# Key/value bias row by matmul, a pack split in two, deviations on ScalarE, the last router tile by tile: an eight-core decoder kernel

## The chip, the cores and the metric

The kernel runs on all eight cores of one Trainium2 chip. Each core takes 4 of the 32 batch entries and exchanges nothing with the others. A core has TensorE (matmuls, 128x128, into PSUM), VectorE (DVE), ScalarE (ACT, activation functions), GpSimd (POOL), and SyncE (SP), whose queue issues most transfers; ScalarE can issue some too. Each engine runs its own program in order and waits on semaphores. The metric is the time in microseconds of the slowest core.

## The reference, cut to what matters

Two decoder layers over x (32x64x128) with a context of the same shape, norms without gain or bias behind each part:

```python
x = _layernorm(x + _L0_attn_ref(x, ...))        # A: linear attention, phi = elu + 1
x = _layernorm(x + _L0_xattn_ref(x, ctx, ...))  # B: attention on the context, 16 heads of 8
x = _layernorm(x + _L0_ffn_ref(x, ...))         # C: 2 shared and 4 routed experts, 2 best of 4
x = _layernorm(x + _L1_attn_ref(x, ...))        # D: causal self-attention with rotary positions
x = _layernorm(x + _L1_xattn_ref(ctx, x, ...))  # E: context attention, relative bias, key mask
x = _layernorm(x + _L1_ffn_ref(x, ...))         # F: one expert of 8, weighted by its softmax

def _layernorm(x, axis=-1, eps=1e-05):
    m = jnp.mean(x, axis=axis, keepdims=True)
    v = jnp.var(x, axis=axis, keepdims=True)
    return (x - m) / jnp.sqrt(v + eps)
```

In A, with `qkv = x @ W_qkv + b_qkv`, a state `kv = sum over s of phi(k) v` and the sum of phi(k) are formed per batch entry and head, and the output is `phi(q) @ kv / (phi(q) @ sum)`. In F the weight is `probs[:, 7]` of `softmax(x @ Wr.T)`, and only expert 7 is computed.

## The kernel before, in words

A core has 256 tokens in two tiles of 128 (t = 0, 1), each of two batch entries. Activations stand twice: tokens on partitions (for norms and softmax), and turned, features on partitions (`xT`, for projections). All is float32; a program matmul of float32 is two instructions in the trace. The order of work is written out by hand, one block per engine, with counting semaphores; nothing is scheduled.

The norms are numbered 0 (behind A) to 5 (behind F). Of each tile VectorE takes statistics (`stats`, `mean_var`) and adds eps (`var_eps`, L858 or L873), GpSimd raises it to the power -0.5 (`rstd`, L1071), VectorE normalizes (`x_new`, L877), TensorE turns the tile (L349), ScalarE copies it out of PSUM (`xT`, L677).

The start: SP's queue issues the turned x, the key/value bias row replicated to all partitions (`bkv`), the rest of pack A, the context, pack B (578 KB, all weights of B and the key and value weights of E), x, the mask, the small rows, and then the experts' weights. ScalarE's queue issues the first part of pack A. TensorE runs fillers (L292, matmuls on nothing, which stand in gaps all through the kernel), the key/value and query projections (L302, L304), the state matmuls (L312), the context projection of B (L327, L330), and only then the output matmuls of A (L319) and the context projection of E. VectorE adds `bkv` (L792), forms phi (L796), masks the state (L810, L812), and does heads, residual (`y_A`, L838) and norm 0. ScalarE takes exp and relu of the biased keys, then copies the projected context (`kT_B`, values, masked keys, `kT_E`). GpSimd makes constants (L1076 to L1083, three of which need pack B) and masks half of B's keys (L1103) before the powers of norm 0.

Layers B, D and E share `attention_body`: softmax over scores, probabilities turned and applied, output projection, norm. In B TensorE and ScalarE also compute the relative bias of E between these steps (L342, L667). In D the masks, projections and scores of E are put between D's last steps. F first computes the router of both tiles (L952 to L956) with the exponential as a power of e on GpSimd (L1088), because ScalarE then holds the table for Gelu.

## Time and profile before

| | us |
|---|---|
| median of 3 runs (lowest to highest) | 104.04 (103.96 to 104.54) |
| the profiled execution | 103.94 |
| its span, core 1, the slowest | 102.2 |
| spans of the cores 0 to 7 | 98.5, 102.2, 101.4, 98.1, 99.2, 102.0, 101.9, 99.1 |
| busy on core 1: TensorE, VectorE, ScalarE, GpSimd | 85.1, 49.5, 46.2, 25.4 |

The span runs from the first to the last instruction of a core. Times in the rows are microseconds from its start, unless ns is said. "PEld" is TensorE's weight load, "SPq" the queue of SP. A busy share is no bound by itself: the engines hand work to each other in a chain, and what counts is who is waited for.

### The profile page before, as it was taken

Reading aid. Unit: us, or ns where it says so; the run is one execution under the profiler, and the core shown is the slowest. Engines: PE = TensorE matmul, PEld = TensorE weight load, DVE = VectorE, ACT = ScalarE, POOL = GpSimd, SP = SyncE. Lnnn points to the kernel's source line nnn. Section 1 sums busy time; section 2 is a strip of 40 time slices with the busy share of each in tenths; the row PEclk is TensorE's granted clock in tenths of the full one; section 3 lists DMA queues with packets and bytes.
Section 4 is the critical chain, followed back from the end, with each engine's and each line's share of the span. In section 5 each row is a group of like instructions: output and inputs, shape, how many; then the busy total and the mean of one; then the engine's idle time right before and its main releaser. Section 6 shows DMA issues by size and latency. Waiting matters only on the chain.

```text
span 102.2 us, 1931 instructions; the slowest of 8 cores (98.1 to 102.2 us)
## 1 busy us (share of the span) xinstructions
PE 85.1 (83%) x733; PEld 61.4 (60%) x733; DVE 49.5 (48%) x165; ACT 46.2 (45%) x109; POOL 25.4 (25%) x39
## 2 busy tenths in 40 slices
PE   6934099999899999999999998759999979979700
PEld 2513075333788889999999875228855348837600
DVE  0106409629826159212022659998251795441271
ACT  5006019734851875775554022658412258355200
POOL 7201037440002200180000213992031000034630
PEclk9995555999999999999999999999999999999996
DMA  2989999999000000000000000000000000000001
GB/s 47 116 108 293 319 338 329 343 278 235 36 0 6 0 0 0 3 6 0 0 0 0 0 0 0 6 0 0 0 6 0 0 0 0 0 6 0 0 0 55
DMA packets 2735, 6.46 MB, mean 63 GB/s; under 512 B 291, under 2 KB 1445, under 8 KB 2726
## 3 DMA queue, kind: packets, MB, share of 16 engines
q1 hardware_dynamic: 2582, 6.14, 22.5%
q10 hardware_dynamic: 144, 0.20, 0.6%
q8 instruction: 6, 0.10, 0.4%
q14 instruction: 3, 0.02, 0.1%
HBM read 6.21 MB, written 0.13 MB: 62 GB/s over the span
## 4 chain that ended last, share of the span: by engine, by line
PE 52%; DVE 22%; DMA 10%; POOL 5%; ACT 4%; issue 3%; SPq 2%; POOLq 1%
PE ps_s L529 10%; DMA pb<-in_pack_b 10%; PE ps_m L436 7%; PE ps_s L549 5%; DVE shifted L911 4%; DVE row_max L904 4%; PE ps_t L427 4%; PE ps_m L549 3%; POOL g_exp L1088 3%; PE ps_s L358 3%; DVE k_heads_D L897 3%; PE ps_s L292 2%; POOL rstd L1071 2%; DVE x_new L877 2%; PE ps_s L413 2%
## 5 line engine op out<-in xcount | busy, mean ns | idle before, releaser
L1071 POOL TENSOR_TENSOR rstd<-var_eps,minus_half 128x1 f32<-128x1 f32 x12 | 6.6, 552 | 45.8 <-DVE var_eps L858 31.2
L753 ACT ACTIVATE shifted<-ps_s,pc 128x256 f32<-128x256 f32 x28 | 13.0, 474 | 8.7 <-PE ps_s L529 8.7
L529 PE MATMUL ps_s<-xT,w_ff 128*128 128x256 f32 x56 | 15.9, 384 | 0.0
L904 DVE TENSOR_REDUCE row_max<-ps_s 128x8 f32<-128x512 f32 x12 | 8.0, 684 | 4.8 <-PE ps_s L413 4.7
L292 PE MATMUL ps_s<-nothing 128*128 128x512 bf16 x27 | 9.4, 449 | 0.9 <-POOL nothing L1124 0.9
L698 ACT ACTIVATE probs<-shifted 128x512 f32<-128x512 f32 x12 | 7.3, 630 | 4.9 <-DVE shifted L911 4.9
L529 PEld LDWEIGHTS ps_s<-xT,w_ff 128*128 128x128 f32 x56 | 8.8, 191 | 0.5 <-ACT shifted L753 0.3
L427 PE MATMUL ps_t<-pa,probs 128*128 128x128 f32 x48 | 7.3, 285 | 2.1 <-ACT probs L698 2.1
L427 PEld LDWEIGHTS ps_t<-pa,probs 128*128 128x128 f32 x48 | 5.0, 140 | 6.0 <-ACT probs L698 4.0
L911 DVE TENSOR_TENSOR shifted<-ps_s,row_max 128x512 f32<-128x512 f32 x12 | 8.0, 686 | 0.2
L549 PEld LDWEIGHTS ps_s<-w_ff,shifted 128*128 128x128 f32 x48 | 7.2, 191 | 0.6
L703 ACT COPY probsT<-ps_t 128x512 f32<-128x512 f32 x12 | 6.7, 585 | 1.5 <-PE ps_t L427 1.3
L549 PE MATMUL ps_s<-w_ff,shifted 128*128 128x128 f32 x48 | 7.3, 274 | 0.0
L413 PE MATMUL ps_s<-k_heads_B,qT 64*64 64x512 f32 x32 | 6.0, 608 | 0.0
L549 PEld LDWEIGHTS ps_m<-w_ff,shifted 128*128 128x128 f32 x32 | 4.8, 191 | 0.4
L1121 POOL TENSOR_TENSOR rel_lo<-probs,rel_hi 128x512 fp32r<-128x512 f32 x2 | 2.5, 1269 | 9.6 <-ACT rel_hi L673 9.6
L292 PEld LDWEIGHTS ps_s<-nothing 128*128 128x128 bf16 x27 | 2.9, 116 | 3.2 <-issue 1.6
L549 PE MATMUL ps_m<-w_ff,shifted 128*128 128x128 f32 x32 | 4.9, 274 | 0.0
L845 DVE RECIPROCAL den_inv<-ps_m 128x16 f32<-128x16 f32 x6 | 1.5, 258 | 6.5 <-PE ps_m L436 6.5
L327 PE MATMUL ps_s<-ctxT,pb 128*128 128x256 f32 x4 | 2.4, 707 | 2.6 <-DMA pb<-in_pack_b 2.6
L983 DVE SCALAR_TENSOR_TENSOR y_C<-ps_m,g_weights,y_C 128x128 f32<-128x128 f32 x4 | 1.2, 347 | 5.9 <-PE ps_m L549 5.9
L549 PEld LDWEIGHTS ps_t<-w_ff,shifted 128*128 128x128 f32 x32 | 3.9, 192 | 0.1
(166 smaller groups left out, 156.2 us busy)
## 6 DMA issues: line engine op xcount, KB each, us to landing
w_ff<-in_w_experts SPq DMA_DIRECT2D x7, 512.0 KB, 11.9
pc<-in_pack_c SPq DMA_DIRECT2D x1, 605.0 KB, 10.5
pb<-in_pack_b SPq DMA_DIRECT2D x1, 578.0 KB, 9.9
b<-in_b_rows SPq DMA_DIRECT2D x1, 448.0 KB, 15.3
pa<-in_pack_a ACTq DMA_DIRECT2D x1, 192.5 KB, 3.1
pa<-in_pack_a SPq DMA_DIRECT2D x1, 140.0 KB, 7.5
xT<-in_xT SPq DMA_DIRECT2D x1, 128.0 KB, 2.9
bkv<-in_bkv_lin SPq DMA_DIRECT2D x1, 128.0 KB, 6.2
```

The lines of the kernel that those rows point to most:

```text
L292: pe.matmul(bank_[:], nothing[:].broadcast_to([P, P]), nothing[:].broadcast_to([P, 512]), start=True, stop=True)
L413: mm = pe.matmul(ps_s[t][half][batch(b), :], q[rows_, batch(b)], k_heads[lay.name][rows_, t * BT + b, :, :], start=False, stop=True, skip_ ...
L427: mm = pe.transpose(ps_t[half][:, i * P:(i + 1) * P], probs[:, t, first:first + 2, :], ident)
L436: mm = pe.matmul(ps_m[t][batch(b), i * 2 * HV:(i + 1) * 2 * HV], probsT[:, t, i, batch(b)], v_heads[lay.name][:, t * BT + b, i, :], start= ...
L529: pe.matmul(h_bank[j % 3][:, 0:N], w1(e, j % FB), xT[:, 1 + 3 * f, :], start=True, stop=True)\
L549: mm = pe.matmul(acc_bank[group][t][:, t * D:(t + 1) * D], h[:, k % RING, tok(t)], w2(e, j % FB), start=first and (t == 0 or group == NE), ...
L698: act.activation(probs[:, t, some, :], shifted[:, t, some, :], ACT.Exp, scale=HD**-0.5 if lay is not LAYER_E else 1.0).then_inc(s_exp, 1)
L703: act.copy(probsT[:, t, half * PAIRS:(half + 1) * PAIRS, :], ps_t[half][:])\
L753: act.activation(h[:, k % RING, :], h_bank[j % 3][:, 0:N], ACT.Relu if f == 0 else ACT.Gelu, bias=bias[:, j:j + 1]).then_inc(s_h, 1)
L904: dve.tensor_reduce(row_max[:, t, half * HH:(half + 1) * HH], ps_s[t][half][:].rearrange("p (h k) -> p h k", k=S), AX.X, ALU.max).then_inc ...
L911: dve.tensor_tensor(shifted[:, t, some, :], ps_s[t][half][:].rearrange("p (h k) -> p h k", k=S), row_max[:, t, some].unsqueeze(2).broadcas ...
L1071: pool.tensor_tensor(rstd[:, t, :], var_eps[:, t, :], minus_half[:], ALU.pow).then_inc(s_rstd, 1)
```

## The change

- The bias of keys and values is no longer replicated by a transfer and added by VectorE. It comes as a row beside the other rows (`row`, partition 0, zeros below), and a matmul of ones with it opens the accumulation. Keys and values go to different PSUM banks; ScalarE takes exp and relu of the keys from PSUM, VectorE copies only the values (`v_ones`). The zeroing of `row` is now GpSimd's second instruction, and SP waits for it before its second load.
- The first part of pack A is now only the key/value weights; pack B comes in two parts, with the keys, values and key bias of B first.
- TensorE computes A's output matmuls before B's context projection.
- The deviation of norms 1, 2 and 3 is exp(-0.5 ln(var + eps)) on ScalarE, with a table set that holds both, loaded at the start.
- In B VectorE normalizes tile 0 before it takes tile 1's statistics.
- F's router and norm 5 run tile by tile; two fillers instead of five stand between layer E and F; the second half of the result is stored from ScalarE's queue.

```diff
-            sp.dma_start(bkv[:], bkv_lin.broadcast_to([P, 2 * D])).then_inc(s_bkv, 16)
+            sp.wait_ge(s_row_zero, 1)
+            sp.dma_start(row[0:1, :], rows).then_inc(s_rows, 16)
             sp.dma_start(pa[:, FIRST_A:], pack_a[:, FIRST_A:]).then_inc(s_pa, 16)
             sp.dma_start(ctxT[:], ctxT_in).then_inc(s_ctx_in, 16)
-            sp.dma_start(pb[:], pack_b).then_inc(s_pb, 16)
+            sp.dma_start(pb[:, 0:FIRST_B], pack_b[:, 0:FIRST_B]).then_inc(s_pb_first, 16)
             sp.dma_start(x_in[:], x.rearrange("(t p) d -> p t d", p=P)).then_inc(s_x_in, 16)
+            sp.dma_start(pb[:, FIRST_B:], pack_b[:, FIRST_B:]).then_inc(s_pb, 16)
...
+                pe.wait_ge(s_rows, 16)
+                for t in range(T):
+                    pe.matmul(ps_t[t][:, 0:D], ones, R("bkv_lin")[:, 0:D], start=True, stop=False)
+                for t in range(T):
+                    pe.matmul(ps_s[1][0][:, t * D:(t + 1) * D], ones, R("bkv_lin")[:, D:], start=t == 0, stop=False,
+                              skip_group_check=True)
...
+                pe.wait_ge(s_pa, 16)
                 pe.matmul(ps_m[0][:, 0:N], A("wq_lin"), xT_0[:], start=True, stop=True).then_inc(s_lin_q, 1)
-                keep_busy(ps_s[1][1], 1)
...
             for t in range(T):
                 lin_state(t)
+            for t in range(T):
+                lin_out(t)
             project_context(0, "B")
-            for t in range(T):
-                lin_out(t)
             project_context(1, "E")
...
-            keep_busy(ps_s[0][0], 5)
+            keep_busy(ps_s[0][0], 1)
+            gate(1, 0)
+            keep_busy(ps_s[0][0], 1)
             turn_x(4, 1)
-            for t in range(T):
-                gate(1, t)
+            gate(1, 1)
             feed_forward(1)
...
+            def deviation(n, t):
+
+                act.wait_ge(s_eps, 1)
+                act.wait_ge(s_mean, normed(n, t))
+                act.activation(log_var[:, t, :], mean_var[:, t, 1:2], ACT.Ln, bias=eps[:]).then_inc(s_log, 1)
+                act.wait_ge(s_log, (n - BY_LOG[0]) * T + t + 1)
+                act.activation(rstd[:, t, :], log_var[:, t, :], ACT.Exp, scale=-0.5).then_inc(s_rstd, 1)
...
+                else:
+                    deviation(lay.norm + 1, 0)
                 take_xT(lay.norm + 1, 0)
                 if following:
                     take_q(following, 0)
+                if lay is not LAYER_E:
+                    deviation(lay.norm + 1, 1)
...
+            act.wait_ge(s_x, normed(5, 1))
+            act.dma_start(out[P:2 * P, :], x_new[:, 5, 1, :]).then_inc(s_out, 16)
...
-                dve.wait_ge(s_bkv, 16)
-                for t in range(T):
-                    dve.wait_ge(s_lin_kv, t + 1)
-                    dve.tensor_tensor(kv_ones[:, t, 0:2 * D], ps_t[t][:, 0:2 * D], bkv[:], ALU.add)\
-                        .then_inc(s_lin_biased, 1)
+                dve.wait_ge(s_lin_kv, T + 1)
+                dve.tensor_copy(v_ones[:, :, 0:D], ps_s[1][0][:, 0:T * D].rearrange("p (t d) -> p t d", t=T))\
+                    .then_inc(s_v_lin, 1)
...
-                pool.wait_ge(s_gate, GATE_STEPS + 2)
-                pool.tensor_tensor(g_exp[:], base_e[:], g_shifted[:], ALU.pow).then_inc(s_gate_exp, 1)
+                for t in range(T):
+                    pool.wait_ge(s_gate, GATE_STEPS + 2 * (t + 1))
+                    pool.tensor_tensor(g_exp[:, t, :], base_e[:, t, :], g_shifted[:, t, :], ALU.pow)\
+                        .then_inc(s_gate_exp, 1)
```

TensorE at the start, before. `nothing` are the fillers, `pa` pack A, `phi_k` the keys' features.

```order
L292 MATMUL ps_s<-nothing 128x512 x7
L302 MATMUL ps_t<-pa,xT 128x256 x2
L304 MATMUL ps_m<-xT,pa 128x256
L292 MATMUL ps_s<-nothing 128x512
L312 MATMUL ps_s<-kv_ones,phi_k 128x129 x2
L312 MATMUL ps_t<-kv_ones,phi_k 128x129 x2
L327 MATMUL ps_s<-ctxT,pb 128x256
L330 MATMUL ps_s<-pb,ctxT 64x64 x8
L319 MATMUL ps_m<-state,phi_q 64x144 x4
L327 MATMUL ps_s<-ctxT,pb 128x256
```

The same after:

```order
L292 MATMUL ps_s<-nothing 128x512 x7
L301 MATMUL ps_t<-row 128x128 x2
L303 MATMUL ps_s<-row 128x128 x2
L308 MATMUL ps_t<-pa,xT 128x128 x2
L311 MATMUL ps_s<-pa,xT 128x128 x2
L315 MATMUL ps_m<-xT,pa 128x256
L324 MATMUL ps_s<-v_ones,phi_k 128x129 x2
L324 MATMUL ps_t<-v_ones,phi_k 128x129 x2
L331 MATMUL ps_m<-state,phi_q 64x144 x4
L339 MATMUL ps_s<-ctxT,pb 128x256
L342 MATMUL ps_s<-pb,ctxT 64x64 x8
```

Four matmuls of `row` open the accumulations, and the output matmuls (`state`, now L331) stand ahead of both context projections.

GpSimd at the start, before, from the first constant on. `k_heads_B` are the masked keys of B, `rstd` the powers of norm 0.

```order
L1076 CAST id<-pa 128x128
L1078 CAST causal<-pb 128x64
L1079 CAST ident_r<-pa 128x128
L1081 ISA
L1081 TENSOR_SCALAR key_neg<-mask_in 2x128
L1083 CAST select<-pb 2x128
L1103 TENSOR_TENSOR k_heads_B<-kT_B,pa 128x4x256
L1071 TENSOR_TENSOR rstd<-var_eps,minus_half 128x1 x2
```

The same after:

```order
L1124 CAST id<-pa 128x128
L1125 CAST ident_r<-pa 128x128
L1155 ISA
L1155 TENSOR_TENSOR k_heads_B<-kT_B,pa 128x4x256
L1129 CAST causal<-pb 128x64
L1131 TENSOR_SCALAR key_neg<-mask_in 2x128
L1133 CAST select<-pb 2x128
L1119 TENSOR_TENSOR rstd<-var_eps,minus_half 128x1 x2
```

The masked keys now stand ahead of the three casts that need pack B and the mask, and all of them ahead of the powers.

ScalarE from layer D's heads to layer E's first probabilities, before:

```order
L713 ACTIVATE headsT<-ps_m,pc 128x128 x2
L677 COPY xT<-ps_m 128x128
L684 COPY qT<-ps_m 128x128
L677 COPY xT<-ps_m 128x128
L684 COPY qT<-ps_m 128x128
L698 ACTIVATE probs<-shifted 128x512 x2
```

The same after (`log_var` is the logarithm):

```order
L734 ACTIVATE headsT<-ps_m,pc 128x128 x2
L692 ACTIVATE log_var<-mean_var,eps 128x1
L694 ACTIVATE rstd<-log_var 128x1
L698 COPY xT<-ps_m 128x128
L705 COPY qT<-ps_m 128x128
L692 ACTIVATE log_var<-mean_var,eps 128x1
L694 ACTIVATE rstd<-log_var 128x1
L698 COPY xT<-ps_m 128x128
L705 COPY qT<-ps_m 128x128
L719 ACTIVATE probs<-shifted 128x512 x2
```

Each tile's deviation is two instructions; that of tile 1 stands behind the copy of layer E's first queries. ScalarE's table loads stand at its start and behind layer E's heads, two in either program.

In F the steps of the router stand once per tile on VectorE, first both tiles' subtraction of the maximum, then for each tile sum, reciprocal, weight and the start of y_F; behind the second tile's, each tile's sum, statistics and deviation follow together. GpSimd has two powers of 8 columns where it had one of 16.

## Rows read from the trace of the kernel before

In a timeline a row is: start in us, us busy, engine, line, operation, output <- inputs, and in brackets the engine's idle time before it and who ended it.

**Rows 1.** The page, part 2: TensorE clock granted in 40 slices of the span, tenths.

```profile
PEclk9995555999999999999999999999999999999996
```

**Rows 2.** The page, part 6: three loads; KB each, us from issue to landing.

```profile
pb<-in_pack_b SPq DMA_DIRECT2D x1, 578.0 KB, 9.9
...
pa<-in_pack_a SPq DMA_DIRECT2D x1, 140.0 KB, 7.5
...
bkv<-in_bkv_lin SPq DMA_DIRECT2D x1, 128.0 KB, 6.2
```

**Rows 3.** Timeline, core 1, start to 20 us: start, us, what [idle before <-releaser].

```profile
3.85 1.45 PE L302 MATMUL ps_t<-pa,xT 128*128 128x256 f32 x4
...
7.42 0.76 DVE L792 TENSOR_TENSOR kv_ones<-ps_t,bkv 128x256 f32<-128x256 f32 x2 [3.95 <-DMA bkv<-in_bkv_lin]
...
8.84 0.80 PE L312 MATMUL ps_s<-kv_ones,phi_k 64*128 64x129 f32 x4 [2.89 <-DVE phi_k L796]
...
11.13 0.17 DVE L812 TENSOR_TENSOR state<-pa,ps_t 128x16 f32<-128x16 f32 x1
...
12.63 1.19 PE L327 MATMUL ps_s<-ctxT,pb 128*128 128x256 f32 x2 [2.56 <-DMA pb<-in_pack_b]
...
14.66 1.17 PE L319 MATMUL ps_m<-state,phi_q 128*64 128x144 f32 x8
...
14.92 0.47 ACT L648 ACTIVATE kT_B<-ps_s,pb 128x256 f32<-128x256 f32 x1 [5.34 <-PE ps_s L330]
...
15.48 1.91 POOL L1103 TENSOR_TENSOR k_heads_B<-kT_B,pa 128x1024 f32<-128x1024 f32 x1 [1.76 <-ACT kT_B L648]
...
16.36 1.18 DVE L838 TENSOR_TENSOR y_A<-heads,x_in 128x128 f32<-128x128 f32 x1
...
19.31 0.37 ACT L662 COPY kT_E<-ps_s 128x256 f32<-128x256 f32 x1
...
19.91 0.27 ACT L677 COPY xT<-ps_m 128x128 f32<-128x128 f32 x1 [0.22 <-PE ps_m L349]
```

**Rows 4.** Timeline of core 3, context projection and key copy.

```profile
9.54 0.67 PE L327 MATMUL ps_s<-ctxT,pb 128*128 128x256 f32 x2 [0.62 <-DMA pb<-in_pack_b]
...
10.87 0.47 ACT L648 ACTIVATE kT_B<-ps_s,pb 128x256 f32<-128x256 f32 x1 [2.10 <-PE ps_s L330]
```

**Rows 5.** Timeline, core 1, ScalarE after layer B.

```profile
33.59 1.06 ACT L667 COPY probs<-ps_s 128x512 f32<-128x512 f32 x1
...
34.71 0.27 ACT L677 COPY xT<-ps_t 128x128 f32<-128x128 f32 x1
```

**Rows 6.** Timeline, core 1, norm 2.

```profile
57.55 0.30 DVE L870 BATCH_NORM_AGGREGATE mean_var<-stats 128x2 f32<-128x6 f32 x2
...
58.56 0.35 DVE L877 TENSOR_SCALAR x_new<-y_C,mean_var,rstd 128x128 f32<-128x128 f32 x1 [0.53 <-POOL rstd L1071]
```

**Rows 7.** Timeline, core 1, before layer E's scores.

```profile
77.71 0.27 ACT L684 COPY qT<-ps_m 128x128 f32<-128x128 f32 x1 [0.93 <-PE ps_m L371]
...
78.50 0.27 PE L349 MATMUL ps_m<-pa,x_new 128*128 128x128 f32 x1
```

**Rows 8.** Timeline, core 1, last feed-forward.

```profile
91.20 0.41 DVE L877 TENSOR_SCALAR x_new<-ps_t,mean_var,rstd 128x128 f32<-128x128 f32 x1 [0.66 <-POOL rstd L1071]
...
93.30 2.91 POOL L1088 TENSOR_TENSOR g_exp<-base_e,g_shifted 128x16 f32<-128x16 f32 x1 [2.14 <-DVE g_shifted L953]
...
94.42 1.95 PE L549 MATMUL ps_t<-w_ff,shifted 128*128 128x128 f32 x16
...
99.83 0.35 DVE L877 TENSOR_SCALAR x_new<-y_F,mean_var,rstd 128x128 f32<-128x128 f32 x1 [0.17 <-POOL rstd L1071]
```

**Rows 9.** Groups of instructions by form: line, engine, form, count | busy, mean ns.

```profile
L1071 POOL TENSOR_TENSOR rstd<-var_eps,minus_half 128x1 f32<-128x1 f32 x12 | 6.6, 552 | 45.8 <-DVE var_eps L858 31.2 <-DVE var_eps L873 14.5
...
L713 ACT ACTIVATE headsT<-ps_m,pb 128x128 f32<-128x128 f32 x2 | 0.7, 373 | 1.5 <-PE ps_m L443 1.5
...
L761 ACT ACTIVATE warm<-warm 128x1 f32<-128x1 f32 x1 | 0.2, 203 | 0.0
```

More of the change, by code:

```diff
@@ L35 @@
 EPS = 1e-5
+BY_LOG = (1, 2, 3)
 NEG = -(2.0**100)
@@ L1016, in feed_forward_F @@
                         .then_inc(s_sum_F[t], 1)
-                both_statistics(5, [y_F[:, t, :] for t in range(T)])
+                    dve.wait_ge(s_sum_F[t], 2)
+                    collect(5, t, y_F[:, t, :])
+                    variance(5, t)
                 for t in range(T):
                     normalize(5, t, y_F[:, t, :])
-            dve.memset(warm[:], 0.0).then_inc(s_warm, 1)
-            dve.memset(kv_ones[:, :, 2 * D:], 1.0)
+            dve.memset(eps[:], EPS).then_inc(s_eps, 1)
+            dve.memset(v_ones[:, :, D:], 1.0)
             dve.wait_ge(s_zeros, 3)
@@ L1124, in _ @@
             pool.memset(nothing[:], 0.0).then_inc(s_nothing, 1)
+            pool.memset(row[:], 0.0).then_inc(s_row_zero, 1)
             pool.memset(minus_half[:], -0.5).then_inc(s_minus_half, 1)
@@ L1136, in _ @@
             add_output_bias(LAYER_B)
-            for t in range(T):
-                deviation(1, t)
             split_relative_bias()
-            for t in range(T):
-                deviation(2, t)
             for t in range(T):
@@ L1145, in _ @@
             mask_keys("E", slice(0, HH))
-            for t in range(T):
-                deviation(3, t)
             for t in range(T):
```

136 lines of the change are left out of this document (78 added, 58 removed).

## The prediction

> **What bounds the kernel now.** I read four views: the granted clock, the loads with their landings, the timeline of the slowest core, and the groups of one form. Three things are to be seen.
>
> First, the opening waits on transfers. The key/value projection starts at 3.85 us, but its bias row, a 1 KB row copied to 128 partitions, lands 6.2 us after its issue, so VectorE stands 3.95 us and adds the bias at 7.42. TensorE starts the first context projection at 12.63, when the second pack lands. The linear attention's output (L319) stands behind it in TensorE's program, at 14.66, though its last input, the state, was written by 11.30 [rows 2, 3]. TensorE has the lower of its two levels (1.2 instead of 2.4 GHz) in slices 5 to 8 of 40, about 7.7 to 17.9 us [rows 1], after it had stood for most of the time between the projections and L312. Core 3, which keeps the higher level, takes 1.33 us from the context projection to the key copy (9.54 to 10.87) where core 1 takes 2.29 (12.63 to 14.92) [rows 3, 4].
>
> Second, from the first normalized tile (xT at 19.91) to about 91 us the work is a chain of TensorE, VectorE and ScalarE pieces; the five norms in it each pay a pass through GpSimd's power, 0.55 us apiece [rows 9].
>
> Third, the tail: one power over 16 columns takes 2.91 us (93.30 to 96.21) while the matmuls are over at 96.37. Everything from there to the last normalize at 99.83 is serial [rows 8].
>
> The sum below is made against the profiled execution: 103.94 us, of which the span is 102.2 and 1.7 lie around it. The median of the three runs, 104.04, is 0.1 above it.
>
> **The start.** The replicated load goes; the row comes with the other rows, one partition wide, in the second place of SP's queue, behind a GpSimd memset that now stands second there. SP waits for that memset, at most about as long as the issue of the load that is gone. TensorE's fillers run until about 4 us anyway, so I cost the row's landing at nothing; if it lands later, the projections slip by the same. New on the path are four bias matmuls, eight instructions. The 16 instructions of the same 128x128 form take 1.95 us at the higher level [rows 8], so eight are 1.0 us there and 2.0 at the lower. Keys are then ready near 5.5 to 6.5 us; two key and two value matmuls, the exponentials on ScalarE directly from PSUM, and VectorE's value copy ahead of its two feature additions bring the state matmuls (8.84 before) to 7.0 to 7.6, a gain of 1.2 to 1.8. They also stand behind the query projection, which now waits for the rest of the first pack. That pack's rest lands at 9.14 before (1.64 + 7.5) [rows 2], with the replicated load ahead of it in the queue; without it I expect 5 to 6.
>
> State to its end took 2.46 us (8.84 to 11.30) [rows 3]. With 2.1 to 2.3 of it, the output matmuls start at 9.2 to 9.9 instead of 14.66, and the context projection follows 1.1 us later, near 10.4 to 10.9, instead of 12.63: the pack in two parts puts what it needs (1 KB per partition, after the context) well ahead of that. Its 2.29 us at the lower level give the key copy at 12.7 to 13.2. From the key copy to xT two engines are level. ScalarE works without a gap through value copies, masked keys and the second context (14.92 to 19.68), then xT: 4.99 us. GpSimd, whose order is new (keys of B, then three casts, only then the deviations), needs 0.56 to the mask, 1.91 for it, about 0.9 for the casts and 0.56 for the power, 0.35 and 0.4 for normalize and transpose: 4.7 us [rows 3, 6, 9]. So the VectorE norm chain, which is earlier by 5 us, gains nothing of that: what is late next is ScalarE and GpSimd behind the key copy. xT comes at 17.4 to 18.2 instead of 19.91. **Gain 2.2 us**, the low half of it on a core where the bias matmuls run at the lower level, since the slowest of eight sets the time. Bounds: 0.5 (nothing lands earlier) to 3.8 (higher level throughout: 1.1 to 1.33 instead of 2.29, and half of 1.17 for the outputs, on top).
>
> **The three norms on ScalarE.** A 128x1 activation takes 0.20 us; a bias pointer costs 0.10 more (0.37 for the 128x128 copy with bias, 0.27 for the one without) [rows 5, 9]. Logarithm 0.30, exponential 0.20, 0.05 between them: 0.55, as much as the power; what is saved is VectorE's addition of eps, 0.2, and one handover.
> Norm 2, between the feed-forward and layer D, is on the path with nothing else on ScalarE. The mean of tile 0 is there at 57.73 and the normalize starts at 58.56; now 57.73 + 0.05 + 0.55 = 58.33 [rows 6]. **Gain 0.2**, bounds 0 and 0.4.
> Norm 1: ScalarE runs in order, and tile 1's deviation stands behind the xT copy of tile 0 and ahead of the relative-bias copy, 33.59 to 34.65, behind which the xT of tile 1 starts at once at 34.71 [rows 5]. Logarithm, wait and the start of the exponential push both by 0.4. The router and the feed-forward wait for that xT. Tile 0's own deviation is earlier, but TensorE comes to its transpose only behind the bias matmuls. **Loss 0.4**, bounds 0 and 0.6.
> Norm 3: tile 1's deviation stands behind the copy of layer E's first queries, which starts at 77.71. Logarithm from 77.88, exponential to 78.4, normalize (0.41) to 78.85, while TensorE takes the transpose of that tile at 78.50 today, out of its queue and without a wait, with layer E's scores right behind it [rows 7, 8]. **Loss 0.4**, bounds 0.1 and 0.6.
>
> **The tail.** The power by tile: 1 column takes 0.55 us and 16 take 2.91, so 0.157 a column, and 8 take 1.65 [rows 8, 9]. Tile 0's router no longer waits for tile 1. VectorE is free of the last norm at 91.61, two small steps bring its power to 92.07; both powers end at 95.4 instead of 96.21, because the first runs beside the norm and router of tile 1. That is 0.8. Between the two, VectorE multiplies and adds three operands for tile 0, two of them in SBUF, while GpSimd computes. The one row of that kind is the addition of y_A at 16.36: 1.18 us against 0.27 for its second tile, ending with GpSimd's mask [rows 3]. Taken over, it costs 0.15 behind the second power. By the Trainium skill (SBUF — State Buffer, Who interferes with whom) a VectorE instruction with two SBUF inputs and a GpSimd one that reads SBUF hold the shared pair one at a time, for the whole instruction; by that rule the same 0.15 is due, and the tail without it would gain 0.8; the row at 16.36 agrees with the rule.
> Behind it each tile's sum, statistics and deviation now stand together, which for the last tile is as long as before (96.24 to 99.83), since the two powers no longer queue. The matmuls end at 96.37, before the last tile's sum can start, and are not waited for. The last store leaves when x_new is there on either queue, so the second queue gives nothing. **Gain 0.65**, bounds 0 and 1.0. Three of the five fillers between layer E and the last feed-forward go; they lie in waits for VectorE.
>
> **Sum.** 103.94 - 2.2 - 0.2 + 0.4 + 0.4 - 0.65 = **101.7 us**.
>
> **The rivals.**
> A. The slowest core keeps the higher level through the start. For it: TensorE's gaps shrink from 2.9 us before L312 to half, and core 3 kept it. Against: most cores did not, and the slowest one counts. Start -3.8: 100.1.
> B. The landings don't move: it was not the replicated row that held the queue but the crowd of small loads. For it: the data ahead of the second part of pack B is as much as before. Then the query projection stands until about 8 us, the state matmuls come near 8.4, and the start gives 1.0: 102.9.
> C. Slower. TensorE now ends the second context early and stands until GpSimd has done mask, casts and power. If its clock falls in that stand, the masks, projections, scores and transposes behind it run at the lower level for some 5 us of work: the two forms that both levels show (1.33 and 2.29 us) make each us 1.7, so +3 us, less what the earlier start gained. For it: the level that core 1 shows around L312, after a stand of 2.9 us, is the lower one [rows 1, 3]. Against: the stand ahead of xT is short (under 2 us by my times) and five fillers lie in it. It decides once the lower level there lasts for more than some 3.5 us of work, which is what eats the gain. 101.7 + 3 = 104.7.
> D. ScalarE's order costs nothing, the two losses are hidden: 100.9. Against: both places show the following work starting without a wait.
> That the change does not do what it says, that each logarithm brings a table load, is excluded by the program's order: it has two table loads, as before.
>
> **Chances.** Forecast 50% (own range 101.0 to 102.3), A 19%, B 17%, C 7%, D 7%. The range, which leaves out most of C and the far end of A, is 99.8 to 103.4. About 0.5% (0.5 us) is what a measurement of this kernel can tell from no change: faster by more 88%, within 6% (B with a poor tail), slower 6%.
>
> **What would show it.** State matmuls near 7.3, output matmuls near 9.5 ahead of the context projection, key copy near 13, xT(0) near 17.7 right behind a ScalarE without gaps; ScalarE's two small steps ahead of the relative-bias copy, and TensorE waiting some 0.4 us for x_new before layer E's scores; two powers of 1.65 us. Wrong would make it: a pack landing that still stands ahead of the state matmuls, clocks that differ from the ones assumed, or a power whose price does not go by columns.

## The result and the profile after

The changed kernel takes **104.89 us** (median of 20 runs) and the kernel before 104.05 (20 runs). The ratio is 1.0074, 95% interval 1.0051 to 1.0098: slower by 0.7%, against a forecast of 101.7 and a range of 99.8 to 103.4. What happened is rival C, which I had given 7%.

The page of the changed kernel (its slowest core, 5; the execution took 105.0 us), the clock granted to TensorE in 40 slices, beside [rows 1]:

```profile
PEclk9999997555799999999999999999999999999998
```

The low slices have moved from 7.7 to 17.9 us to about 17 to 27 us. The view of spans and clocks says that this is not so on every core:

```profile
core 2: 99.6 us, clock 0.983
core 3: 97.6 us, clock 0.995
...
core 5: 103.0 us, clock 0.947
```

The cores differ: 1, 3, 4 and 6 never fall and end at 97.6 to 98.4; 0 and 5 fall early for some 10 us and end near 103; 7 falls early for some 7 us and again near its end, at 101.8; 2 falls only near its end, at 99.6. Over the 20 runs 42 of 160 core spans were 102 us or more, and at least one core of eight in 19 of the 20 runs. The slowest core sets the metric, so this is nearly always paid.

The timeline of core 5 at its start (start, us busy, engine, line, operation, output <- inputs, idle time before and its releaser), for [rows 3]:

```profile
5.86 1.04 PE L308 MATMUL ps_t<-pa,xT 128*128 128x128 f32 x4
...
9.89 0.95 PE L331 MATMUL ps_m<-state,phi_q 128*64 128x144 f32 x8 [1.02 <-DVE phi_q L827]
...
10.76 0.70 PE L339 MATMUL ps_s<-ctxT,pb 128*128 128x256 f32 x2
...
12.12 0.47 ACT L661 ACTIVATE kT_B<-ps_s,pb 128x256 f32<-128x256 f32 x1 [3.47 <-PE ps_s L342]
...
12.37 0.15 DVE L886 TENSOR_SCALAR var_eps<-mean_var 128x1 f32<-128x1 f32 x1
...
12.68 1.91 POOL L1155 TENSOR_TENSOR k_heads_B<-kT_B,pa 128x1024 f32<-128x1024 f32 x1 [5.24 <-ACT kT_B L661]
...
13.25 1.26 PE L292 MATMUL ps_s<-nothing 128*128 128x512 bf16 x5
...
15.45 1.06 POOL L1119 TENSOR_TENSOR rstd<-var_eps,minus_half 128x1 f32<-128x1 f32 x2
16.02 0.35 DVE L904 TENSOR_SCALAR x_new<-y_A,mean_var,rstd 128x128 f32<-128x128 f32 x1 [2.89 <-POOL rstd L1119]
...
16.52 0.30 PE L361 MATMUL ps_m<-pa,x_new 128*128 128x128 f32 x1 [2.00 <-DVE x_new L904]
...
16.86 0.27 ACT L698 COPY xT<-ps_m 128x128 f32<-128x128 f32 x1
...
18.97 1.97 PE L425 MATMUL ps_s<-k_heads_B,qT 64*64 64x512 f32 x4
```

The transfers did what was hoped, and more: the keys' matmuls behind the bias at 5.86, the outputs of A at 9.89 instead of 14.66, context of B at 10.76 instead of 12.63 and at the higher level, key copy at 12.12 instead of 14.92, xT at 16.86 instead of 19.91. But TensorE is through with its fillers at 14.51 and stands 2.0 us for x_new. The variance is ready at 12.52; GpSimd takes it at 15.45, because the mask of keys (1.91 us) and three casts stand ahead in its program. From 17.0 on, the clock is at the lower of its two levels. Core 3, which does not fall, stands just as long:

```profile
15.25 0.30 PE L361 MATMUL ps_m<-pa,x_new 128*128 128x128 f32 x1 [2.00 <-DVE x_new L904]
```

So the stand is on nearly every core and the fall only on some; more on that below. By stretch, on core 5 (us, then busy us and count of PE, PEld, DVE, ACT and POOL, granted clock, DMA share, GB/s):

```profile
13.00:17.00 4.00, 2.00 (x20) 0.85 (x15) 0.82 (x3) 3.84 (x13) 3.37 (x6) 1.00 0.98 315
17.00:22.00 5.00, 5.00 (x15) 1.98 (x15) 0.98 (x2) 0.94 (x4) 1.21 (x2) 0.50 1.04 319
22.00:27.00 5.00, 5.00 (x20) 2.30 (x17) 3.75 (x7) 1.92 (x4) 0.00 (x0) 0.50 0.56 133
27.00:32.00 5.00, 4.90 (x84) 4.22 (x82) 1.65 (x6) 2.98 (x6) 0.00 (x0) 0.98 0.00 0
```

The ten microseconds from 17 to 27 pass at 1.2 GHz with TensorE busy throughout; all scores of layer B lie in it. Their 16 matmuls on core 5 (first) and on core 3 (second), with busy us and mean ns:

```profile
L425 PE MATMUL ps_s<-k_heads_B,qT 64*64 64x512 f32 x16 | 5.7, 1078 | 0.0
```

```profile
L425 PE MATMUL ps_s<-k_heads_B,qT 64*64 64x512 f32 x16 | 3.0, 608 | 0.0
```

5.7 us against 3.0. From the first xT to the end of its last normalize core 3 takes 80.0 us, core 5 takes 84.1, and core 1 took 80.3 before. So core against core: 103.94 - 3.05 (xT at 16.86 instead of 19.91) + 3.85 (84.12 instead of 80.27) + 0.3 (what lies around the span, 2.0 instead of 1.7) = 105.0, the profiled time.

On some chips of the runs below one die held a lower clock for 5 to 10 us in mid-run, in the kernel before too, so there I give no ratio and read the spans of the other die, called undisturbed.

### The profile page after: what moved, and what is told of

It is laid out like the page before. It is cut to its first block, busy times and chain, and to the rows that moved or that the text cites. A ratio compares the mean times of both kernels' runs of the same rounds, so it can differ in the third digit from the quotient of the medians.

```text
span 103.0 us, 1954 instructions; the slowest of 8 cores (97.6 to 103.0 us)
## 1 busy us (share of the span) xinstructions
PE 88.8 (86%) x741; PEld 63.2 (61%) x741; DVE 48.9 (47%) x163; ACT 48.3 (47%) x119; POOL 22.7 (22%) x34
## 4 chain that ended last, share of the span: by engine, by line
PE 64%; DVE 17%; POOL 7%; ACT 5%; issue 3%; POOLq 1%; DVEq 0%; ACTq 0%
PE ps_s L541 10%; PE ps_m L448 7%; PE ps_s L425 6%; PE ps_s L561 5%; PE ps_t L439 5%; PE ps_s L292 5%; PE ps_m L561 3%; POOL g_exp L1139 3%; DVE shifted L938 3%; DVE x_new L904 3%; DVE k_heads_D L924 3%; DVE row_max L931 3%; PE ps_s L370 2%; PE ps_t L459 2%; POOL k_heads_B L1155 2%
## 5 line engine op out<-in xcount | busy, mean ns | idle before, releaser
L439 PEld LDWEIGHTS ps_t<-pa,probs 128*128 128x128 f32 x48 | 5.8, 154 | 6.2 <-issue 3.5
L292 PE MATMUL ps_s<-nothing 128*128 128x512 bf16 x23 | 8.7, 467 | 0.9 <-POOL nothing L1176 0.9
L439 PE MATMUL ps_t<-pa,probs 128*128 128x128 f32 x48 | 8.1, 305 | 1.6 <-ACT probs L719 1.6
L425 PE MATMUL ps_s<-k_heads_B,qT 64*64 64x512 f32 x32 | 8.7, 843 | 0.0
L1119 POOL TENSOR_TENSOR rstd<-var_eps,minus_half 128x1 f32<-128x1 f32 x6 | 3.3, 559 | 23.5 <-DVE var_eps L886 23.5
L1164 POOL TENSOR_TENSOR k_heads_D<-qkT,pa 128x384 f32<-128x384 f32 x2 | 1.7, 834 | 16.9 <-DVE qkT L917 16.9
L904 DVE TENSOR_SCALAR x_new<-ps_t,mean_var,rstd 128x128 f32<-128x128 f32 x6 | 2.4, 407 | 5.7 <-ACT rstd L694 5.1
L361 PE MATMUL ps_m<-pa,x_new 128*128 128x128 f32 x6 | 2.0, 330 | 3.0 <-DVE x_new L904 2.9
## 6 DMA issues: line engine op xcount, KB each, us to landing
b<-in_b_rows SPq DMA_DIRECT2D x1, 448.0 KB, 16.2
```

Source lines behind the costliest of these rows:

```text
L292: pe.matmul(bank_[:], nothing[:].broadcast_to([P, P]), nothing[:].broadcast_to([P, 512]), start=True, stop=True)
L425: mm = pe.matmul(ps_s[t][half][batch(b), :], q[rows_, batch(b)], k_heads[lay.name][rows_, t * BT + b, :, :], start=False, stop=True, skip_ ...
L439: mm = pe.transpose(ps_t[half][:, i * P:(i + 1) * P], probs[:, t, first:first + 2, :], ident)
L904: dve.tensor_scalar(x_new[:, n, t, :], y, mean_var[:, t, 0:1], rstd[:, t, :], ALU.subtract, ALU.mult)\
```

## The experiments

Theories. **T1**: the clock falls in the 2 us in which TensorE stands for the first norm, and that takes back what the earlier transfers give. **T2**: the norms on ScalarE cost the time. **T3**: it falls before the last feed-forward, where the fillers went from 5 to 2. **T4**: the falls have nothing to do with where TensorE stands.

### More fillers in the stand

```diff
-            keep_busy(ps_s[0][0], 5)
+            keep_busy(ps_s[0][0], 14)
             pe.wait_ge(s_const, 1)
             turn_x(0, 0)
```

> Changed kernel with 14 instead of 5 fillers (the zero matmuls of 0.22 us) between the context keys of E and the first turn of x, where TensorE stands 2.0 us for the first norm. Theory T1 (the clock falls on some cores because TensorE stands there, and those cores end 4 to 5 us later; this alone makes the change slower): no core at the lower level from 16.5 to 27 us, every core's span about 97.6 to 98.5, time 99.5 to 100.5 us. Rival T3 (the cores fall before the last feed-forward, where the fillers went from 5 to 2): the slowest core stays near 101 to 103 by a fall in the last tenth, time 103 to 105. Rival T4 (the falls are random, whatever stands where): time 104 to 105, with falls at the start as now.

Measured: lowest 100.7, median 101.46, highest 104.04 (5 runs), ratio 0.982 (0.9739 to 0.990); the 99.5 to 100.5 that I had expected was not reached. Core 0's timeline:

```profile
13.03 3.23 PE L292 MATMUL ps_s<-nothing 128*128 128x512 bf16 x14
...
15.23 1.07 POOL L1119 TENSOR_TENSOR rstd<-var_eps,minus_half 128x1 f32<-128x1 f32 x2
...
16.31 0.30 PE L361 MATMUL ps_m<-pa,x_new 128*128 128x128 f32 x1
```

One long group of fillers now covers the wait, and x is turned right behind it, no earlier than before. Nothing else was changed, and 3 to 4 us came back: T1 holds, T2 and T4 fall as main causes. The profiled execution has no core below the higher level at the start. In two others (102.93 and 104.04 us) one or two cores ended at 100.8 to 102.0 with a mean clock of 0.955 to 0.958, of which I have no trace; in the three kernels below that also have 14 fillers and other norms or tails (12 executions, 96 core spans) none is above 98.9. With 10 in place of 14:

> The changed kernel with 10 instead of 5 fillers ahead of the first turn of x (14 gave 100.7 to 101.5). T1: a stand of 0.9 instead of 2.0 us is enough to keep the level; spans of unfallen cores are 0.3 us shorter than with 14 (97.8 to 98.2, since the fillers end before the first x_new), time 100.3 to 101.3, with now and then a fall before the last feed-forward (+1). Rival (any stand here lets some core fall): one or more cores at 101.5 to 103, time 103.5 to 105.

Measured: 100.69 in the profiled execution, where TensorE still stands 0.9 us and no core falls at the start. In the three others (up to 108.67) a core or a pair had a clock of 0.853 to 0.936, and I have no trace of them: this point rests on one execution.

### Fewer fillers before the last feed-forward

Core 3 of the run with 14 fillers shows a second place; its clock in 40 slices:

```profile
PEclk9999999999999999999999999999999999995799
```

The eight matmuls of the last feed-forward on that core, and on core 0, which did not fall:

```profile
88.66 3.54 PE L541 MATMUL ps_s<-xT,w_ff 128*128 128x256 f32 x8
```

```profile
89.81 1.99 PE L541 MATMUL ps_s<-xT,w_ff 128*128 128x256 f32 x8
```

3.54 against 1.99 us; from the first xT to the end core 3 took 81.2 us and the seven others 80.0. So T3 is real, but costs 1.2 us on a core, and decides only where no core falls early.

On top of the 14 fillers:

```diff
-            keep_busy(ps_s[0][0], 1)
+            keep_busy(ps_s[0][0], 4)
             gate(1, 0)
```

> As the kernel with 14 fillers, and 4 instead of 1 fillers ahead of the second router's first tile, before the last feed-forward. T3 (falls before the last feed-forward matter): 1 us or more faster than with 14 fillers alone, and no core's last two slices at the lower level. T1 alone: within 0.3 us of it, or slower by up to 0.5 because the three fillers (0.66 us) delay the router's matmuls.

Measured: 100.86 (100.61 to 100.97), ratio 0.9713 (0.9684 to 0.9742); 32 core spans, none above 98.9. The time from first xT to end is 80.1 to 80.3 on every core, some 0.15 more than on the unfallen ones above: the fillers delay a little and remove the scatter. With fillers at all four waits of that place, on another chip:

> The changed kernel with nothing but fillers added: 14 instead of 5 ahead of the first turn of x, and 3 ahead of the first turn of norm 4, 2, 2 and 2 around the second router. By T1 and T3 no core falls anywhere: 100.4 to 100.9, 4 us faster than the changed kernel, and 0.6 slower than with the norms on GpSimd (100.06). Rival (14 fillers alone do it, those of the tail only delay): as fill14 in its best executions or slower, 100.7 to 101.5.

```diff
+                    keep_busy(ps_s[0][0], 3)
                 turn_x(n, 0)
...
-            keep_busy(ps_s[0][0], 1)
+            keep_busy(ps_s[0][0], 2)
             gate(1, 0)
-            keep_busy(ps_s[0][0], 1)
+            keep_busy(ps_s[0][0], 2)
             turn_x(4, 1)
+            keep_busy(ps_s[0][0], 2)
             gate(1, 1)
```

Measured: 102.21 beside 104.99 of the kernel before. Cores 0 to 3, undisturbed, ended at 97.2 to 98.8 us in all but one of 11 runs (99.9) and no slice of theirs ahead of the last is low in the trace. The time itself missed my 100.4 to 100.9, as cores 4 to 7 were slower. The seven fillers show no gain over the three.

### The start alone, and the rest alone

The start of the change, with norms and tail as before and 5 fillers, run three times, the last time beside the changed kernel itself. Against the changed kernel its edit is, in the main lines:

```diff
-BY_LOG = (1, 2, 3)
+BY_LOG = ()
...
-            keep_busy(ps_s[0][0], 1)
-            gate(1, 0)
-            keep_busy(ps_s[0][0], 1)
+            keep_busy(ps_s[0][0], 5)
             turn_x(4, 1)
-            gate(1, 1)
+            for t in range(T):
+                gate(1, t)
```

> Only the start of the change (bias rows by matmul, second pack in two, outputs ahead of the context keys, GpSimd with its mask of keys ahead of its casts), 5 fillers as in both kernels; norms and tail as before. T1 (the start alone makes the stand of 2 us in which the clock falls, and the fall takes back what the earlier landings give): one to four cores at the lower level from about 16.5 to 27 us, slowest span 102 to 102.8, time 104.0 to 104.8; with 14 fillers the same kernel gave 100.48. Rival (the norms on ScalarE or the new tail are needed for the loss): 100.3 to 102.

> The start of the change alone, on another chip (the first one ran all kernels slower, the kernel before by 1.2 us). T1: one or more cores fall from about 16.5 to 27 us, slowest span 102 to 102.8, time 104.0 to 104.8; ratio to the kernel before 1.000 to 1.008. Rival (norms or tail are needed for the loss): 100.3 to 102.

> The start of the change alone, on one chip with the whole change. Runs so far: 101.9 to 105.4, by whether a core that falls at 16 to 17 us stays down for 3 us (span 100) or for 10 us (span 102.8). If the start alone makes the loss: the same as the whole change within 0.4 us. If the norms or the tail add to it (0.6 minus 0.4): 0.2 us faster than the whole change, whose slowest core is down for 10 us.

> The changed kernel once more, beside the start alone on one chip: 104.5 to 105, slowest core 102.5 to 103 with a clock of 0.947 over its span. By T1 its share of cores that stay down for 10 us is that of the start alone, since both are the same program up to 28 us.

Measured on three chips: 104.14 beside 105.15 of before, 102.97 beside 104.51, 106.32 beside 104.99. On the last chip the whole change took 104.84. The times spread from 101.4 to 106.5 (one was 111.66, with every core at a mean clock under 0.85), and two granted clocks of one execution show why, core 0 (first) and core 1 of the third run:

```profile
PEclk9999997555799999999999999999999999999998
```

```profile
PEclk9999996699999999999999999999999999999995
```

Both fell at the same place. Core 1 came back after some 3 us and ended at 99.6, core 0 after 10 and ended at 102.7. On undisturbed cores the start alone has a span of 102 or more in 2 of 20, 2 of 20 and 5 of 28 cases (without the run of 111.66), the whole change in 5 of 28 on the last chip. So the start alone has the same fall, on the chip with both runs at the same rate, and the norms and the tail are not needed for it; the same kernel with 14 fillers takes 100.48 (below). That the start alone is also slower than the kernel before is not shown: it was 1.0% and 1.5% faster on the first two chips and 1.3% slower on the third. My expectation of one sure time, 104.0 to 104.8, was wrong: it depends on how long the slowest core stays down.

Five traces have this start with five fillers: the changed kernel twice and the start alone three times. In them 38 of 40 cores stand 2.0 us (the other two 1.7 and 1.8), and 19 fall. What differs is when a core gets there, counted from the start of its span. Of the 14 cores with that stand that turned x before 15.7 us none fell; of the 19 from 15.7 to 16.1 us 14 fell, 13 of them for some 3 us and one for 7; the 5 from 16.2 us on all fell, and all for 10 us. So the cores whose inputs come last also have the long fall, and they set the time. That is how the two go together in these traces; the cause of it is not shown.

The opposite, norms on ScalarE and the new tail behind the start of before:

```diff
+BY_LOG = (1, 2, 3)
...
-            keep_busy(ps_s[0][0], 5)
+            keep_busy(ps_s[0][0], 1)
+            gate(1, 0)
+            keep_busy(ps_s[0][0], 1)
             turn_x(4, 1)
```

> The norms' deviations on ScalarE and the new tail, with the start of the kernel before (bias added on VectorE, second pack in one, 5 fillers, mask of keys behind the casts). From the runs so far: the slowest core keeps the landings and falls of the start before (time 103.9), norms +0.6, tail -0.4, together 104.0 to 104.4; falls of the last tenth of up to 1 us on cores that are not the slowest may lift it to 104.8. Rival (the loss of the change sits in the norms and the tail, and the start is a gain as forecast): 105 and over.

Measured: 105.13 (104.51 to 106.21) beside 104.51. Of the undisturbed cores 0 and 2 show the early falls of before, 0 and 1 a late one. The figure lies in the range of the rival (105 and over), but this chip also ran the kernel before at 104.51, and 0.6 above it fits my own case with late falls (up to 104.8 beside 103.9) as well. The run decides nothing on what norms and tail cost; the two runs of norms and tail below, at the held clock, do.

### Before, with its clock held

```diff
                 pe.matmul(ps_m[0][:, 0:N], A("wq_lin"), xT_0[:], start=True, stop=True).then_inc(s_lin_q, 1)
-                keep_busy(ps_s[1][1], 1)
+                keep_busy(ps_s[1][1], 10)
...
+            keep_busy(ps_s[1][1], 4)
             project_context(0, "B")
...
-            keep_busy(ps_s[0][0], 5)
+            keep_busy(ps_s[0][0], 12)
```

> The kernel before, with more fillers where TensorE stands at its start: 10 instead of 1 behind the queries' matmul of layer A, 4 new ones behind its state, 12 instead of 5 ahead of the first turn of x. T1 (in both kernels the slowest core is one whose clock fell in a stand of TensorE at the start; the change moved the stand, it did not remove it): no falls, spans of 98 to 100 on every core, time 100.5 to 102. Rival (before, the late landings of the bias rows and the second pack bound the slowest core, not the clock): time stays within 0.7 of 103.9, since fillers make no transfer earlier and can only delay.

Measured: 102.95, ratio 0.9921 (0.9894 to 0.9948). In the trace no core falls at the start, and yet the time is only 0.8% better. Core 2:

```profile
8.17 0.76 DVE L793 TENSOR_TENSOR kv_ones<-ps_t,bkv 128x256 f32<-128x256 f32 x2 [4.69 <-DMA bkv<-in_bkv_lin]
...
12.39 0.67 PE L327 MATMUL ps_s<-ctxT,pb 128*128 128x256 f32 x2 [0.94 <-DMA pb<-in_pack_b]
```

VectorE waits 4.69 us for the bias row and TensorE 0.94 us, behind four fillers, for the second pack: at the full clock the kernel before is bound by these two landings on its slower cores (first xT at 17.9 to 18.7 us on four cores, 16.0 to 16.8 on the other four). The rival in that expectation was half right. The run also says what the change is worth when neither clock falls: the slowest first xT comes at 16.6 with 14 fillers instead of 18.7.

### Norms back on GpSimd, tail back

On top of the 14 fillers:

```diff
-BY_LOG = (1, 2, 3)
+BY_LOG = ()
```

with the powers in their old places in GpSimd's program and norm 1's old order on VectorE.

> As the kernel with 14 fillers, but the deviations of norms 1, 2 and 3 are on GpSimd again and tile 1's statistics of norm 1 ahead of tile 0's x_new, as before the change. If my steps were right (norm 1 +0.4, norm 2 -0.2, norm 3 +0.4 for ScalarE): this is about 0.6 us faster than the kernel with 14 fillers. Rival D (ScalarE's order costs nothing, the shorter path gains): it is 0.2 to 0.6 us slower. From the two traces at the full clock I read 0.29 lost at norm 1, 0.2 gained at norm 2, 0.47 lost at norm 3: 0.5 faster.

Measured: **100.06** (100.01 to 100.58), ratio 0.965 (0.9616 to 0.9685). First xT to end: 79.4 to 79.6 instead of 80.0. Norm 3 of tile 1 on core 0, on ScalarE (first) and on GpSimd:

```profile
74.45 0.27 ACT L705 COPY qT<-ps_m 128x128 f32<-128x128 f32 x1 [0.93 <-PE ps_m L383]
74.61 0.30 ACT L692 ACTIVATE log_var<-mean_var,eps 128x1 f32<-128x1 f32 x1
...
74.94 0.20 ACT L694 ACTIVATE rstd<-log_var 128x1 f32<-128x1 f32 x1
...
75.18 0.41 DVE L904 TENSOR_SCALAR x_new<-ps_t,mean_var,rstd 128x128 f32<-128x128 f32 x1 [2.50 <-ACT rstd L694]
...
76.01 0.27 ACT L698 COPY xT<-ps_m 128x128 f32<-128x128 f32 x1 [0.87 <-PE ps_m L361]
```

```profile
72.48 0.55 POOL L1113 TENSOR_TENSOR rstd<-var_eps,minus_half 128x1 f32<-128x1 f32 x1 [1.14 <-DVE var_eps L880]
...
73.07 0.41 DVE L898 TENSOR_SCALAR x_new<-ps_t,mean_var,rstd 128x128 f32<-128x128 f32 x1 [0.66 <-POOL rstd L1113]
...
73.87 0.27 ACT L705 COPY qT<-ps_m 128x128 f32<-128x128 f32 x1 [0.94 <-PE ps_m L383]
...
74.96 0.27 ACT L698 COPY xT<-ps_m 128x128 f32<-128x128 f32 x1 [0.83 <-PE ps_m L361]
```

On ScalarE the logarithm stands behind the copy of the queries and x_new follows that copy by 0.46 us; on GpSimd x_new is there 0.8 ahead of it. From one turned tile to the next, on core 0: norm 1 costs 0.30, norm 2 gives 0.20 to 0.30, norm 3 costs 0.46 to 0.56. Sum: 0.55 lost; I had forecast 0.6.

> The start of the changed kernel with 14 fillers ahead of the first turn of x, and the three norms' deviations and the whole tail (second router, fillers, last norm, stores) as before the change. My step said that the new tail is worth 0.65 us; from the traces at the full clock I read 0.75. So this is 0.6 to 0.8 us slower than the same kernel with the new tail (100.06 us): 100.6 to 100.9. Rival (two powers of 1.65 us in place of one of 2.91 and one order less give back what the order gains): within 0.2 of 100.06.

Measured: 100.48 (100.26 to 100.66), ratio 0.9677 (0.9638 to 0.9716). First xT to end 80.2 instead of 79.45: the new tail is worth 0.75 inside the span. The two medians stand 0.42 apart, their intervals overlap.

### What holds the first norm back: the order on two engines

```diff
-            keep_busy(ps_s[0][0], 5)
+            keep_busy(ps_s[0][0], 1)
             pe.wait_ge(s_const, 1)
...
-                pool.wait_ge(s_kT, 1)
-                mask_keys("B", slice(HH // 2, HH))
                 pool.wait_ge(s_pb, 16)
                 pool.tensor_copy(causal[:], W("causal")).then_inc(s_const, 1)
...
             for t in range(T):
                 deviation(0, t)
+            pool.wait_ge(s_kT, 1)
+            mask_keys("B", slice(HH // 2, HH))
```

> Changed kernel; on GpSimd the two powers of the first norm stand ahead of the mask of B's keys (1.91 us) instead of behind it and three casts; the fillers there go from 5 to 1. T1 with the order of GpSimd as its cause: rstd at about 11.9 instead of 14.7 us, first x_new at about 12.2, TensorE stands less than 0.5 us, the first turn of x comes 2.5 to 3 us earlier, no core falls there; time 97 to 98.5 us. Rival: the mask of keys, now behind the powers, is late for the first scores (12.4 to 14.3, plus B's projection) and the stand only moves there: the gain of the start is under 1.5 us, time 99 to 100.5, or 103 to 105 if the clock falls in the moved stand.

Measured: 104.69 (104.54 to 104.86), where I had expected 97 to 98.5, and all eight cores fell. Timeline of core 0:

```profile
12.29 1.15 POOL L1119 TENSOR_TENSOR rstd<-var_eps,minus_half 128x1 f32<-128x1 f32 x2 [0.51 <-DVE var_eps L886]
...
12.87 0.34 DVE L904 TENSOR_SCALAR x_new<-y_A,mean_var,rstd 128x128 f32<-128x128 f32 x1
...
13.29 1.71 ACT L669 ACTIVATE k_heads_B<-kT_B,pa 128x256 f32<-128x256 f32 x4
...
13.37 0.30 PE L361 MATMUL ps_m<-pa,x_new 128*128 128x128 f32 x1
...
13.40 1.91 POOL L1153 TENSOR_TENSOR k_heads_B<-kT_B,pa 128x1024 f32<-128x1024 f32 x1
13.47 1.93 DVE L904 TENSOR_SCALAR x_new<-y_A,mean_var,rstd 128x128 f32<-128x128 f32 x1 [0.26 <-POOL rstd L1119]
...
15.03 1.13 ACT L655 COPY v_heads_E<-ps_s 64x128 f32<-64x128 f32 x4
...
16.45 0.27 ACT L698 COPY xT<-ps_m 128x128 f32<-128x128 f32 x1
...
16.78 0.80 PE L383 MATMUL ps_m<-xT,pb 128*128 128x128 f32 x2 [2.68 <-ACT xT L698]
```

The power comes at 12.29 and x is turned at 13.37, 3 us earlier than in the run with 14 fillers. But ScalarE has B's masked keys (1.71), E's values (1.13) and E's keys (0.37) ahead of the copy of xT, which waits till 16.45; TensorE stands 2.68 us (2.1 to 2.7 on the eight cores), the longest of all, and the fall is the surest. The fillers had also gone from 5 to 1, so how much of the fall is due to them and how much to the order was not separated. The engine that was in second place took over whole. So both orders were changed, with the three norms on GpSimd and one filler ahead of the first turn: on ScalarE the first xT and queries go ahead of E's copies, TensorE takes tile 0's scores ahead of the second turn.

```diff
                 last.then_inc(s_kh["B"], 1)
+                take_xT(0, 0)
+                take_values("B", ps_s[1][0][:, 0:BT * S], 0, s_vBE)
+                take_q(LAYER_B, 0)
...
             project(LAYER_B, 0)
+            keep_busy(ps_t[0], 4)
+            scores(LAYER_B, 0, 0)
             turn_x(0, 1)
```

> Start of the changed kernel, three norms on GpSimd as before the change, new tail; on GpSimd the powers of norm 1 go ahead of the mask of keys, and on ScalarE the first xT and q ahead of the copies of E's context (with powers moved alone the copies held the first xT back by 2.8 us, all cores fell, 104.69). TensorE: scores of tile 0 ahead of the second turn of x, 4 fillers ahead of them. If the order of GpSimd and ScalarE is the cause of the stand: first scores at 14.5 to 15.5 instead of 16.9 us (core at full clock, counted as in the changed kernel), no fall, 1 to 2 us faster than the same kernel with 14 fillers in the old order (100.06): 98.2 to 99.2. Rival (mask of keys or x_new of tile 1, which shares the mask's time on VectorE, 1.93 instead of 0.35 us, gives a new stand): 99.5 to 100.5, or 103 and over with falls.

Measured: 99.58 at best, median 100.16 (5 runs), ratio 0.9645 (0.959 to 0.9699). Core 4:

```profile
12.40 0.35 DVE L898 TENSOR_SCALAR x_new<-y_A,mean_var,rstd 128x128 f32<-128x128 f32 x1
...
13.46 0.24 ACT L700 COPY xT<-ps_m 128x128 f32<-128x128 f32 x1
...
15.05 1.08 PE L425 MATMUL ps_s<-k_heads_B,qT 64*64 64x512 f32 x4
```

Scores at 15.05, no stand above 0.5 us between A's outputs and these scores, and no early fall on any core. That was the expected gain on the cores, though not the expected time of 98.2 to 99.2: five cores of eight had the late fall (97.2 to 97.8 us, against 95.4 to 96.1): the cheap place T3 had become the one that decides. Hence the last two, with the seven fillers of the tail shown above, and one with norm 2 on ScalarE, run on two chips:

```diff
-BY_LOG = ()
+BY_LOG = (2,)
```

> The kernel with the new order of its start (it gave 99.58 to 100.2, with 5 of 8 cores at the lower level from 87.9 to 91 us, 1.3 us longer than the other three), and fillers where TensorE waits from 84.2 to 87 us: 3 new ones ahead of the first turn of norm 4, 2 instead of 1 ahead of the router and ahead of the second turn, 2 new ones ahead of the router's second tile. If the falls before the last feed-forward come of these waits: no slice under full clock ahead of 91 us on any core, spans 95.5 to 96.8, time 98.2 to 98.9. Rival (they come of something earlier, or of the heavier work itself): falls stay on some core, 99.5 to 100.3.

> As the kernel with fillers in the tail too, and the deviations of norm 2 alone on ScalarE (Ln and Exp, tile 0 then tile 1). My step said -0.2 for norm 2, the traces at full clock read -0.20 to -0.25 for the first xT of norm 2: 0.2 us faster than its neighbour, 98.0 to 98.7. Rival (ScalarE waits there for mean_var, or the gain of the first tile is lost behind the second): within 0.1 of it.

> The kernel with the new order of its start, fillers in the tail and norm 2 on ScalarE, on another chip (0.951 of the kernel before on the first one, where cores 0 to 3 ran at 0.8 of the clock for 10 us). All spans 95 to 97, no fall on any core, time 98.0 to 98.8. Rival: a core of eight falls in the stand of 0.4 us ahead of the first turn of x or before the last scores of layer B (0.46 us): 99.3 to 102.

Measured: 100.33 and 100.03 beside 105.15 of the kernel before. On the undisturbed cores 4 to 7 the spans were, but for one execution of the first kernel (141.34 us) in which the whole chip was slower, 95.1 to 97.0 and 94.9 to 96.7, in the traces without a fall, and norm 2 takes 0.3 to 0.4 off the time from first xT to end (80.7 to 80.9, and 80.3 to 80.5). On the other chip **99.37** (99.13 to 99.74) beside 104.51, spans of 95.5 to 97.8. Core 0's clock:

```profile
PEclk9999999999999999999999999999999999999996
```

It is faster than the kernel before by some 5% on both chips, though no interval is given there. Its undisturbed cores ended by 96.9, which with 1.9 around the span is 98.8; that is worked out, not measured, and none of the three expectations (98.0 to 98.9) was reached.

## Why the prediction was wrong, point by point

- **The start, -2.2**: the mechanism was right and too small. xT came 3.05 us earlier on the slowest core, within the bounds of 0.5 to 3.8. The state matmuls came at 8.15 on core 5, later than my 7.0 to 7.6, since the bias matmuls took 1.9 us there (3.99 to 5.86; 1.2 on core 3), not 1.0. But the part behind them ran at the higher level (context to key copy 1.36 instead of 2.29), which I had given to rival A. That GpSimd and ScalarE would be next, level with each other, was right as well [rows 3].
- **The step that failed** is the one behind it: the sum takes the work behind xT as it was, so that TensorE's new stand costs nothing but its own wait. The runs show a fall in that stand that costs the slowest core 4.1 us from the first xT to the end (84.1 on core 5, 80.0 on core 3); with fillers in the stand 3 to 4 us of the time came back. I saw that TensorE would be done early and wait for GpSimd, put it under C with 7%, and argued that the stand was short, under 2 us, with five fillers in it. It was 2.0 us behind the fillers, so neither half of that argument protects. Core 3 of before stood 1.8 us at the same place without falling, half of the cores at 2.0 fell, all at 2.1 to 2.7 did: the stand had been there before on a core that I had open, and I looked only at core 1, where it was 0.24. The row of core 3 before:

```profile
15.52 0.30 PE L349 MATMUL ps_m<-pa,x_new 128*128 128x128 f32 x1 [1.77 <-DVE x_new L877]
```

  The price of C (+3, and 104.7 in all) was of the right size: 4.1 and 105.0. That 104.7 comes so near is in part luck, since the start gave 0.85 more than in my sum and the fall took 1.1 more.
- **The weight of one core of eight.** Three of four cores of the changed kernel end below 102 us. I put a chance on a case where I should have put one on each core: at 1 core in 4, as in the 20 runs, at least one of eight is that slow nine times in ten, if the cores are independent; it was in 19 of 20 runs.
- **Norm 1 +0.4, norm 2 -0.2, norm 3 +0.4**: measured +0.30, -0.2 to -0.3, +0.46 to +0.56. Right, and ScalarE's order is what costs (rival D falls). With the tail, core 3 of the changed kernel takes 80.0 us from first xT to end where core 1 of before took 80.3: -0.3, against -0.05 in my sum.
- **The tail, -0.65**: 0.75 inside the span at the full clock. Two powers took 1.64 each, as worked out. The lock of 0.15 did not come. The rows of core 5:

```profile
93.63 3.26 POOL L1139 TENSOR_TENSOR g_exp<-base_e,g_shifted 128x8 f32<-128x8 f32 x2 [0.92 <-DVE g_shifted L1003]
...
95.95 0.35 DVE L1016 SCALAR_TENSOR_TENSOR y_F<-b,g_probs,x_new 128x128 f32<-128x128 f32 x1
...
100.63 0.35 DVE L904 TENSOR_SCALAR x_new<-y_F,mean_var,rstd 128x128 f32<-128x128 f32 x1 [0.45 <-POOL rstd L1119]
```

  The first multiply-add (L1016, b and x_new, both in SBUF) takes 0.35 us at 95.95, while the second power runs from 95.27 to 96.89. The Trainium skill (SBUF — State Buffer, Who interferes with whom) would let it wait for the power; the measurement decides, it did not. In the run with the powers first, x_new of tile 1 took 1.93 us beside the mask of keys (13.47, mask from 13.40), as that section's exclusive lock has it for a VectorE instruction in a two-port mode: the rule holds for the one pair and not for the other.
- **The fillers of the tail**, which I had dismissed in one sentence as lying in waits: three of five gone costs 1.2 us on the cores that fall there.
- **Rival B** (landings don't move) falls: the second pack's first part was issued at 2.85 us on core 5 and landed 5.5 us later, ahead of its use at 10.76. **Around the span** 0.3 more than I carried over: 2.05 in the changed kernel, 1.8 in every version with the three norms on GpSimd, 1.93 with one on ScalarE; but 1.8 as well with the norms on ScalarE and the old start. Not explained.

## What to carry to other kernels

When an edit makes an engine's inputs come earlier, follow TensorE into the wait where it now stands, and ask what clock it will have in the work behind; a wait saved ahead of light work and paid ahead of dense work can cost more than it gave. Price it on the slowest of all cores, not on the likeliest one. Before a critical instruction is moved up on one engine, read the next engine's queue as well: here GpSimd's order, with four fillers less, made the kernel 3 to 4 us slower than 14 fillers in the old order did, and both orders together brought the cores that did not fall to spans of 95.4 to 96.1 us instead of 96.8 to 98.2. The time stayed at 100.16 beside 100.06, because of the late fall.

## What the runs showed of the hardware that was not expected

- TensorE fell from 2.4 to 1.2 GHz behind a stand of 2.0 us on 19 of 38 cores and behind 2.1 to 2.7 us on all eight of one trace, and stayed up at that place behind stands of 0.4, 0.9 and 1.8 us. The length of one stand does not decide alone: core 7 of the kernel before fell near 10 us behind stands of 1.0 and 1.1 us.
- A fall at one place of one program lasts about 3 us on one core and about 10 on another, in the same execution (99.6 and 102.7 us of span); the long ones were on the cores that came to the stand last.
- The granted clock in the rows does not show all: at the start of core 5 the seven fillers take 3.17 us, 0.45 each, and later five take 1.26, 0.25 each, with a granted clock of 1.00 in both stretches.
- Nine matmuls on zeros, 2 us of work for nothing, are worth 3 to 4 us of the changed kernel, and with fillers in its stands the kernel before gained 0.8%.
- A power of GpSimd on 8 columns takes 1.64 us, and a VectorE multiply-add of two SBUF operands beside it keeps its 0.35 us, while a subtract-multiply beside GpSimd's mask of keys goes from 0.35 to 1.93.
